# Second attention of a two-layer transformer: each score chunk shares its group with a maximum of a later batch, and GpSimd's work is put in another order

## The edit

Every one of the six groups of a batch now holds a score chunk and a maximum: chunk c goes with maximum (c + 3) mod 6, of batch b + 1 for the first three chunks and of batch b + 2 for the last three. For this the transposed queries for the maxima get two buffers instead of one and the transposed keys four instead of two (both in memory that the second layer left unused), the first transposition of queries and keys, the hidden state and the products with the weights move a batch or half a batch ahead, and the second transposition of queries moves from the end of the step to its middle. The pipeline gets one more step at the start (k from -5). On VectorE the inverse square roots of the second layer stand between maxima, and one Newton step is issued apart from the two others. GpSimd's scatter stands between the second and third mask, its gather between the third and fourth; the gather is done for batch b + 5 instead of b + 4 and its scaling by ScalarE stands at the end of the step. The four hunks of stage lists below are those of GpSimd, ScalarE, TensorE (with `four_groups`) and VectorE, in this order. Not shown below are the waits that follow from the new order and the indices of the doubled buffers.

```diff
-        QTx = QTa[:, 0:4 * S].bitcast(f32)
+        QTx = [QTa[:, i * 4 * S:(i + 1) * 4 * S].bitcast(f32) for i in range(2)]
+        KTr = [KT_all[:, i * 8 * S:(i + 1) * 8 * S].bitcast(f32).rearrange("p (v n) -> p v n", v=4) for i in range(4)]
...
-        MAXIMA = ((1, 0), (1, 1), (0, 0), (0, 1), (0, 2), (1, 2))
+        MAXIMA = ((0, 0), (0, 1), (0, 2), (1, 0), (1, 1), (1, 2))
...
-            for k in range(-4, NB + 7):
+            for k in range(-5, NB + 7):
...
+                        stage(4, combine_y)
                         stage(0, mask, 0, 0)
-                        stage(4, gather_y)
+                        stage(-3, back)
                         stage(0, mask, 0, 1)
+                        stage(1, values)
+                        stage(-7, scatter_h)
                         stage(0, mask, 0, 2)
-                        stage(1, values)
-                        stage(4, combine_y)
+                        stage(5, gather_y)
                         stage(0, mask, 1, 0)
-                        stage(-2, back)
+                        stage(-1, residual)
                         stage(0, mask, 1, 1)
-                        stage(-1, residual)
                         stage(0, mask, 1, 2)
-                        stage(-7, scatter_h)
...
                         stage(0, exponential, 0, 0)
-                        stage(1, copy_qa)
+                        stage(2, copy_qa)
+                        stage(0, exponential, 0, 1)
                         stage(-1, copy_o)
-                        stage(0, exponential, 0, 1)
-                        stage(2, copy_h)
                         stage(0, exponential, 0, 2)
-                        stage(2, copy_slots)
+                        stage(0, exponential, 1, 0)
                         stage(-1, copy_y)
-                        stage(4, gate_y)
-                        stage(0, exponential, 1, 0)
+                        stage(1, copy_qm)
                         stage(0, exponential, 1, 1)
+                        stage(3, copy_h)
+                        stage(0, exponential, 1, 2)
                         stage(-3, copy_h2)
-                        stage(0, exponential, 1, 2)
-                        stage(1, copy_qm)
+                        stage(3, copy_slots)
+                        stage(5, gate_y)
...
-                def four_groups(b, c, m):
-                    x = b.plus(1)
-                    scored, maximal = c is not None and b.exists(), m is not None and x.exists()
+                def four_groups(b, c):
+                    m = (c + 3) % 6
+                    x = b.plus(1 + c // 3)
+                    scored, maximal = b.exists(), x.exists()
...
-                        four_groups(b, 0, None)
-                        stage(1, transposed_q)
+                        four_groups(b, 0)
+                        stage(-1, values, 1, 1)
+                        stage(2, transposed_q)
+                        four_groups(b, 1)
                         stage(-1, values, 1, 2)
-                        four_groups(b, 1, 0)
-                        stage(2, transposed_h)
+                        stage(2, transposed_k)
+                        four_groups(b, 2)
                         stage(-1, transposed_o)
                         stage(0, values, 0, 0)
-                        four_groups(b, 2, 1)
-                        stage(2, qkv_products, 0)
-                        stage(2, qkv_products, 1)
+                        four_groups(b, 3)
+                        stage(0, values, 0, 1)
                         stage(-1, transposed_y)
-                        four_groups(b, 3, 2)
-                        stage(0, values, 0, 1)
+                        stage(1, transposed_qm)
+                        four_groups(b, 4)
                         stage(-1, projection)
-                        four_groups(b, 4, 3)
                         stage(0, values, 0, 2)
+                        stage(3, transposed_h)
+                        four_groups(b, 5)
                         stage(-3, transposed_h2)
-                        four_groups(b, 5, 4)
+                        stage(3, qkv_products, 0)
+                        stage(3, qkv_products, 1)
                         stage(0, values, 1, 0)
-                        four_groups(b, None, 5)
-                        stage(2, transposed_k)
-                        stage(0, values, 1, 1)
                         stage(-4, prefix)
                         stage(-3, router_logits)
-                        stage(1, transposed_qm)
...
+                        stage(1, maxima, 3, 4)
+                        stage(-4, compare)
+                        stage(1, maxima, 4, 5)
+                        stage(2, copy_k)
+                        stage(1, maxima, 5, 6)
+                        stage(-1, back_values)
                         step_roots(b, 0)
+                        stage(2, maxima, 0, 1)
                         step_roots(b, 1)
-                        stage(3, front_norm)
-                        stage(1, maxima, 0, 1)
-                        stage(-1, back_values)
-                        stage(-2, back_norm)
-                        stage(1, maxima, 1, 2)
-                        stage(-4, compare)
-                        stage(1, maxima, 2, 3)
+                        step_roots(b, 2)
+                        stage(2, maxima, 1, 2)
+                        stage(-1, back_residual)
                         stage(-4, count)
                         stage(-5, place_rows)
-                        stage(-1, back_residual)
-                        stage(1, maxima, 3, 4)
+                        stage(2, maxima, 2, 3)
                         stage(-4, choose)
-                        stage(1, maxima, 4, 6)
-                        stage(2, copy_k)
+                        stage(4, front_norm)
+                        stage(-2, back_norm)
+                        stage(1, clear_maxima)
                         stage(-3, back_logits)
                         stage(-4, pick)
-                        stage(1, clear_maxima)
```

More of the change, by code:

```diff
@@ L250, in adaln_kernel @@
             own = (("qk_psum", "hidden_ready", "slots_ready", "front_dve", "onehot_ready", "perm_ready", "perm_scaled", "perm_used"),
-                   ("tq_psum", "tk_psum", "qa_ready", "k_ready", "max_psum", "max_done", "cleared",
+                   ("tq_psum", "tqm_psum", "qa_ready", "k_ready", "max_psum", "max_done", "cleared",
                     "up_act", "z_ready", "mid_psum", "s_ready", "ids_ready", "ranking", "ranked", "tops_ready"))[l]
@@ L374, in step @@
                 def step(b, stage):
-                    stage(4, front_loads)
+                    stage(4 + l, front_loads)
                     stage(0, back_loads)
@@ L666, in copy_slots @@
                 def copy_slots(b):
-                    wait(act, q["tq_psum"], b.index(2, -2))
+                    wait(act, q["tqm_psum"], b.index(1, -1))
                     act.wait_ge(q["qkv_psum"], b.index(2, 2))
@@ L684, in copy_qa @@
                     act.wait_ge(q["tq_psum"], b.index(2, 1))
-                    wait(act, q["max_psum"], b.index(6, 0))
-                    nc.scalar.activation(QTx, ps[:, 4, :], ACT.Copy).then_inc(q["qa_ready"], 1)
+                    wait(act, q["max_psum"], b.index(6, -6))
+                    nc.scalar.activation(QTx[b.parity], ps[:, 4, :], ACT.Copy).then_inc(q["qa_ready"], 1)
                 def copy_qm(b):
-                    act.wait_ge(q["tq_psum"], b.index(2, 2))
+                    act.wait_ge(q["tqm_psum"], b.index(1, 1))
                     wait(act, q["score_psum"][1], b.index(3, -3))
@@ L877, in transposed_h @@
                         wait(pe, q["qa_ready"], b.index(1, 0))
+                        wait(pe, q["qk_ready"], b.index(1, -1))
                     for t in range(2):
@@ L932, in transposed_q @@
                     wait(pe, q["cleared"], b.index(1, -1))
-                    wait(pe, q["qk_ready"], b.index(1, 0))
                     slots_transposed(b, 0, 4, q["tq_psum"])
                 def transposed_k(b):
-                    pe.wait_ge(q["qkv_ready"], b.index(2, 2))
-                    slots_transposed(b, 1, 5, q["tk_psum"])
-                def four_groups(b, c, m):
-                    x = b.plus(1)
-                    scored, maximal = c is not None and b.exists(), m is not None and x.exists()
+                    slots_transposed(b, 1, 5, q["tq_psum"])
+                def four_groups(b, c):
+                    m = (c + 3) % 6
+                    x = b.plus(1 + c // 3)
+                    scored, maximal = b.exists(), x.exists()
                     if scored:
@@ L961, in four_groups @@
                                 rows = slice(64 * half + 32 * i, 64 * half + 32 * i + 32)
-                                last = nc.tensor.matmul(ps[:, i, v * S:(v + 1) * S], KTf[b.parity][rows, 2 * kind + v, 0:P],
```

(46 more changed lines are left out.)

## The computation

```python
def _L1_attn_ref(x, w_attn, w_proj):
    b, t, c = x.shape
    qkv = x @ w_attn
    q, k, v = jnp.split(qkv, 3, axis=-1)   # then split into 16 heads
    ...
    att = jnp.einsum('bhqd,bhkd->bhqk', q, k) * (1.0 / math.sqrt(HD))
    att = jnp.where(causal[None, None, :, :], att, -jnp.inf)
    att = jax.nn.softmax(att, axis=-1)
    y = jnp.einsum('bhqk,bhkd->bhqd', att, v)
    y = y.transpose(0, 2, 1, 3).reshape(b, t, c)
    return y @ w_proj
...
x = x + gb * _L0_ffn_ref(h, L0_ffn_router_w, L0_ffn_w1, L0_ffn_w2)
...
h = _layernorm(x, axis=-1) * (1 + ca) + sa
x = x + ga * _L1_attn_ref(h, L1_attn_w_attn, L1_attn_w_proj)
h = _layernorm(x, axis=-1) * (1 + cb) + sb
x = x + gb * _L1_ffn_ref(h, ...)
```

## Where the time went without the edit

| What | Value |
|---|---|
| Median of three runs | 2173.38 us |
| Profiled execution: its own time | 2178.59 us |
| Profiled execution: span | 2176.5 us |
| Busy, TensorE matmul | 1702.1 us (78%) |
| Busy, VectorE | 1278.3 us (59%) |
| Busy, ScalarE | 1056.3 us (49%) |
| Busy, GpSimd | 1088.1 us (50%) |
| Second attention | about 1000 to 1735 us of the span |

### Profiler output for the unedited kernel

How to read it: one execution, slowest core, us unless ns; L and a number is a source line. 1 busy time by engine, 2 the same in 40 slices (tenths; PEclk the granted TensorE clock), 3 DMA queues, 4 the chain that set the end, 5 groups by cost and what they waited for, 6 DMA issues and landing times. The chain is left out here.

```text
span 2176.5 us, 47757 instructions
## 1 busy us (share of the span) xinstructions
PE 1702.1 (78%) x16481; PEld 1220.0 (56%) x16481; DVE 1278.3 (59%) x3638; ACT 1056.3 (49%) x1771; POOL 1088.1 (50%) x1392
## 2 busy tenths in 40 slices
PE   5888888872678999748888888888888549999990
PEld 2444444441368888625555555555555338888880
DVE  6888888877911221135677777777776513333337
ACT  3999999991712222114444444444443113333336
POOL 2555555551054444234657777777765523344430
PEclk7999999995589999959999999999999569999995
DMA  1011110101056666510001111111110166666657
GB/s 51 21 36 36 36 34 29 36 26 31 0 163 183 187 185 181 134 29 15 23 26 36 35 36 36 38 37 34 38 30 26 39 165 199 198 199 197 203 177 232
DMA packets 135125, 185.88 MB, mean 85 GB/s; under 512 B 17899, under 2 KB 108015, under 8 KB 134944
## 3 DMA queue, kind: packets, MB, share of 16 engines
q1 hardware_dynamic: 116576, 148.32, 22.1%
q0 software_dynamic: 17280, 34.64, 6.7%
q10 hardware_dynamic: 1088, 0.53, 0.2%
HBM read 146.49 MB, written 37.85 MB: 85 GB/s over the span
## 5 line engine op out<-in xcount | busy, mean ns | idle before, releaser
L527 POOL TENSOR_SCALAR_AFFINE_SELECT probs_all<-probs_all 128x512 f32<-128x512 f32 (+1 forms) x384 | 316.7, 832 | 378.2 <-ACT probs_all L715 220.6
L1179 PE MATMUL ps<-xT,probs_all 128*128 128x256 f32 x1136 | 283.9, 393 | 40.5 <-DMA probs_all<-exp 27.1
L718 ACT ACTIVATE probs_all<-ps 128x1024 f32<-128x1024 f32 x192 | 196.5, 1023 | 225.7 <-PE ps L962 123.4
L643 POOL DMA_INDIRECT y_dram<-yo,ids x142 | 139.4, 982 | 228.9 <-issue 196.9
L1179 PEld LDWEIGHTS ps<-xT,probs_all 128*128 128x128 f32 x1136 | 207.6, 193 | 82.2 <-issue 33.5
L1653 DVE COPY xT<-ps 128x256 f32<-128x256 f32 x142 | 60.3, 424 | 316.2 <-PE ps L1167 316.2
L1203 PE MATMUL ps<-probs_all,tanh 128*128 128x128 f32 x1704 | 213.5, 275 | 1.8 <-DVE yo L1674 1.2
L1203 PEld LDWEIGHTS ps<-probs_all,tanh 128*128 128x128 f32 x1704 | 207.0, 192 | 6.0 <-issue 1.5
L1382 DVE TENSOR_REDUCE QKx<-ps 128x4 f32<-128x1024 f32 x128 | 156.8, 1225 | 79.0 <-PE ps L982 77.9
L715 ACT ACTIVATE probs_all<-tanh 128x1024 f32<-128x1024 f32 x192 | 199.1, 1077 | 0.0
L962 PE MATMUL ps<-QT,KT_all 32*128 32x256 f32 x1024 | 152.3, 413 | 59.2 <-ACT probs_all L718 31.6
(11 more groups left out here) (278 smaller groups left out, 3543.1 us busy)
## 6 DMA issues: line engine op xcount, KB each, us to landing
probs_all<-exp SPq DMA_DIRECT2D x71, 707.0 KB, 4.3
probs_all<-exp SPq DMA_DIRECT2D x71, 512.0 KB, 4.2
modB<-mod_dram SPq DMA_DIRECT2D x64, 192.0 KB, 3.2
xg<-x_dram SPq DMA_DIRECT2D x71, 130.0 KB, 3.6
y_dram<-yo SPq DMA_DIRECT2D x71, 128.0 KB
probs_all<-y_dram SPq DMA_DIRECT2D x32, 256.0 KB, 4.0
X<-x SPq DMA_DIRECT2D x32, 128.0 KB, 3.0
h_dram<-hB SPq DMA_DIRECT2D x32, 128.0 KB, 3.2
```

The costliest lines, as they stand in the source:

```text
L527: nc.gpsimd.affine_select(out=v, in_=v, compare_op=ALU.is_ge, fill=0.0, base=0, pattern=[[0, v.shape[1]], [1, P]], channel_multiplier=-1). ...
L643: nc.gpsimd.indirect_dma_start(out=y_dram[1][:, :], out_offset=bass.IndirectOffsetOnAxis(ids[j % 8][:, s_:s_ + 1], 0), in_=yo[j % 4][:, s_ ...
L718: nc.scalar.activation(dst, ps[:, 0:2, :].rearrange("p a b -> p (a b)"), ACT.Exp, scale=QK_SCALE).then_inc(q["exp_done"][f], 1)
L1179: last = nc.tensor.matmul(o[:, f * ST:(f + 1) * ST], we[j.slot(4)][:, f * P:(f + 1) * P], xT[j.phase % 2][:, :], start=True, stop=True)
```

## Expected

A chain of TensorE group, then exponential or maximum, bounds the second attention: 18.2 us plus 2.4 us make 20.6 us a batch, 1.9 us less, 61 us over 32 batches. 2173.4 - 61 + 6 = 2118 us, range 2092 to 2150.

## Measured

Run time went down by 1.6%.

The changed kernel takes 2139.23 us (median of four runs, 2137.89 to 2141.06) against 2171.18 us for the kernel before on the same chip: a ratio of 0.984, 95% interval 0.983 to 0.986, or 32 us less. The profiled execution has a span of 2136.1 us, where the one before had 2176.5 us.

The account below looks back on a forecast made before the run.

Parts of the forecast that it names:

- one round a batch fewer: Second attention's chain of TensorE groups: seven rounds become six, the lone score chunk's round of 2.8 us goes.
- The 4.5 us wait for the second transposition: Lone maximum's round, 4.5 us with the wait for transposition and copy: 1.5 us over a normal 3.0 us round go.
- The allowance of 2.4 us for VectorE's long stretches: Second attention: 2.4 us a batch added because roots, statistics and ranking exceed VectorE's 1.5 to 1.7 us beside a maximum.
- six clean rounds: Second attention's batch after both savings, from 22.5 us to 18.2 us, before VectorE's allowance; said not to be reached.
- GpSimd's 19.6 us a batch as a second floor: GpSimd needs about 19.6 us a batch: scatters and gathers 10.2 us, masks, gating and residual the rest.
- The way to the slower side: Four scatters ahead of the third mask, gathers ahead of the fourth: late masks stall TensorE, 23.3 us a batch, 2205 us.
- The size of the old batch and the ends: Old batch 22.5 us, twenty in 450 us; one more run-in step and a longer fill give 6 us back.

Follow-up runs that it names:

- the late mask: Changed kernel with GpSimd's scatter put back behind the last mask and its gather behind the first: 2211.17 us, ratio 1.016 to the kernel before.

## Afterwards

### Why the prediction held, and which term of it failed

**The forecast.** 2118 us, 55 us less than before, in a range of 2092 to 2150; measured 2139 us, 32 us less. The direction and the range hold, the gain came out at little more than half. The kernel before took 2171 us beside the changed kernel and 2175 to 2176 us beside the other runs told here, so a difference of less than 5 us between two of them says nothing.

**Main cause: one round a batch fewer (right).** The pace of the second attention is a chain: a group of products on TensorE, the exponential or the maximum of it, the next group. The forecast said that seven rounds become six and that the copies leave the chain. Six rounds with 21.8 us a batch stand against 22.7 us, and the stretch from the last exponential of a batch to the first of the next fell from 7.60 to 4.79 us. With the changed kernel's buffers, look-ahead and GpSimd order kept but seven groups a batch again, the kernel took 2222.8 us, 83.6 us more than with six; the stretch from the last exponential to the next batch's first was 8.57 us again. Part of that is TensorE's clock, granted at 0.92 to 0.93 of full speed there and at 0.98 to 0.99 in the changed kernel. Batches have two lengths in turn (VectorE's ranking is done in every second one). Where the mean granted clock was 1.00, the longer ones took 23.4 us with seven rounds in place of 22.0 us, and the one shorter one 22.3 us in place of 21.7 us, so the round itself costs 0.6 to 1.4 us a batch. GpSimd's order didn't make the gain: alone in the kernel before it took 2226.5 us against 2175.1 us. With that order, the step from the old look-ahead to the new one with seven rounds left the time nearly where it was (2226.5 to 2222.8 us), and the step from seven rounds to six brought it to 2139.2 us.

**The 4.5 us wait for the second transposition (right).** ScalarE stood idle about 4.6 us before that copy in each batch (92.3 us in 20 batches); it now waits 1.1 us in 21 batches together.

**The allowance of 2.4 us for VectorE's long stretches (the term that failed).** The forecast took 18.2 us for six clean rounds and 2.4 us for roots, statistics and ranking, with VectorE's operations as long as before: 20.6 us a batch. A batch took 21.8 us, so what came on top of the 18.2 us was 3.6 us and not 2.4 us. With GpSimd's masks cut to one head of each chunk the batch took 20.3 us, near the forecast, so the allowance was about right for the work itself. The failed step is that it held nothing for operations that stand in each other's way: VectorE operations that run beside GpSimd's masks and additions are held until these end, and in the new order such pairs fall right ahead of maxima that TensorE waits for. A 0.17 us operation took 0.98 us, two normalizations 1.62 us in place of 0.6. The excess over the shortest operation of each kind is 2.5 us a batch where the kernel before has 1.1 us, about the 1.2 us by which the allowance was too small, and cutting the masks took 1.5 us off a batch (21.8 to 20.3) and 39 us off the kernel (2139 to 2101). That cut also shortens GpSimd's own work, by about 2.9 us a batch; but when 2.5 us of gathers were left out instead, the kernel took 2158 us, 19 us more, and those of its batches that ran at full clock still took 21.5 to 22.2 us. The Trainium skill states in "SBUF — State Buffer", section "Who interferes with whom", that VectorE and GpSimd share one pair of ports, taken for a whole instruction by whichever comes first, by a VectorE copy or tensor-scalar operation in a mode that uses both ports; a VectorE operation with two SBUF inputs contends with a GpSimd operation that reads SBUF. The traces agree: nearly all of the excess is in tensor-scalar operations, copies and two-input operations, 1.7 us of the 2.5 us in ones that end with a mask (in one case at 1406.52 against 1406.49 us), while the maxima, which are reductions from PSUM, took 1.21 to 1.23 us everywhere.

**GpSimd's 19.6 us a batch as a second floor (not the limit here).** Leaving out two of four gathers gained nothing in the later batches: four of 19 ran at full clock and took 21.5 to 22.2 us, 15 had a granted clock of 0.93 and took 23.2 to 23.9 us, and most of the 19 us of loss comes from these. Only the early batches without scatters gained (20.7 to 20.0 us). So what counts is when GpSimd's operations run, not their sum.

**The way to the slower side (it didn't happen, but the danger is real).** The forecast feared four scatters ahead of the third mask. TensorE waited 6.8 us for masks in 450 us, so as placed they do no harm. With scatter and gather put back to their old places the kernel took 2211 us, 72 us more, with 72.6 us of waits of TensorE for one mask in 450 us, and a granted clock of 0.87. So the new places are a condition of the gain.

**The size of the old batch and the ends.** The forecast divided 450 us by 20 batches for 22.5 us; the exponentials give 22.7 us. The first exponential came 4.4 us later (forecast 6), the stretch to the last one became 39.8 us shorter, and the part after the last exponential became 5.0 us shorter (470.1 to 465.1 us), which the forecast had left out. The three terms together: 4.4 - 39.8 - 5.0 = -40.4 us between the two profiled executions.

**Open.** Why TensorE's clock was lower with seven rounds and with half of the gathers isn't shown. The price of the seventh round at full clock rests on five batches. Nor was it separated, with the short masks, how much is the freed VectorE and how much the shorter way from exponential to product.

### What to carry to other kernels

Where a chain of small rounds sets the pace, count the rounds: work that runs alone in one costs the whole round trip (here 2.8 us from group to group for 1.1 us of products). After such a change look at what VectorE and GpSimd now do at the same time: the same operations in a new phase can give back half the gain, and taking load off GpSimd need not help: with half of the gathers gone a mask came to stand beside VectorE's chain, TensorE waited longer there, and the kernel ended 19 us slower. When an experiment's time surprises, split it by batch and granted clock before explaining it.

### What the runs showed of the hardware that was not expected

- VectorE operations of two or four elements a partition, 0.16 us alone, take 0.6 to 1.0 us beside a mask of GpSimd; in one case (0.67 us, with the last gather in front of a mask) the hold began ahead of the mask's own record, whose start is rough in this profile.
- Leaving out 2.5 us of 19.6 us of GpSimd's work in each batch made the kernel 19 us slower, with a granted clock of 0.93 in 15 of 19 batches.
- TensorE's mean granted clock was mostly lower where it had waited longer. In 1200 to 1650 us the kernel before has no wait of TensorE over 1.1 us and a clock of 1.00; the changed kernel ten over 1.5 us and 0.98; with half of the gathers eighteen over 2 us and 0.95; with the late mask seventeen over 4 us and 0.87. The length alone doesn't decide it: with seven rounds and the order kept one wait was over 1.5 us and the clock 0.92, and with GpSimd's new order in the kernel before eighteen were and the clock 0.99. After the late mask most products of 128x256 in the next group took 0.63 us in place of 0.37 us.
